# Values of the second cross attention made during the state-space layer, rows token-major, and the residual gate made in place

### What is the reference?

```python
x = layernorm(x + linear_attention(x))
x = layernorm(x + cross_attention_0(x, ctx, bias, mask))
x = layernorm(x + mixture_of_experts(x))
x = layernorm(x + _L1_attn_ref(x, ...))          # state-space layer
x = layernorm(x + _L1_xattn_ref(x, ctx, ctx, ...))
x = layernorm(x + ternary_ffn(x))

def _L1_attn_ref(x, ...):            # E = 256 channels, N = 16 states, K = 4 taps
    xc, xr = split(x @ W_in + b_in)
    xr = silu(xr)                                  # the residual gate
    xc = silu(causal_conv(xc, conv_w) + conv_b)
    dt, Bm, Cm = split(xc @ x_proj_w)
    delta = softplus(dt @ dt_proj_w + dt_bias)
    # per token: h = exp(delta * A) * h + (delta * xc) * Bm;  y = sum over states of h * Cm
    y = selective_scan(xc, delta, A, Bm, Cm, D_param)
    return (y * xr) @ W_out + b_out

def _L1_xattn_ref(query, key, value, ...):         # 16 heads of 64
    q, k, v = query @ Wq + bq, key @ Wk + bk, value @ Wv + bv
    attn = softmax(einsum('bqhd,bkhd->bhqk', q, k) / 8)
    out = einsum('bhqk,bkhd->bqhd', attn, v).reshape(b, sq, 1024) @ Wo + bo + query
    return layernorm(out) * ln_gamma + ln_beta
```

### Which lines change?

The 156 units of the second cross attention's values are made in the state-space layer: ten in each group, in the same front banks, at the places listed in `places` (the state after which PE makes a unit, the bank, the state at which ACT takes it). ACT copies a unit to one of three stages, and SP stores it at once as rows by token, 512 columns long. The cross attention only loads the values, all heads of a token side by side; so the columns of `c_p` change their order from head-major to token-major, which gives one DVE write, one DVE reduction and the POOL multiplication another access pattern over the same elements. The keys are made in other places of a step. The residual gate is made in `res_gate` itself, without `res_sig`, and at state 5 instead of state 0. Some folding of weights before the first group goes to other PSUM banks and another order.

```diff
+        places = ((1, 0, 3), (3, 0, 5), (6, 0, 8), (6, 1, 8), (7, 1, 9), (10, 0, 12), (13, 0, 15), (13, 1, 15),
+                  (14, 1, 16), (15, 1, 17))
...
             for g in range(NG):
                 load_c(g, 2)
+                store_units(g, 0, 1)
                 if g + 1 < NG:
                     store_rows(g + 1)
                     load_b(g + 1, 0)
+                store_units(g, 1, 2)
+                if g + 1 < NG:
                     load_b(g + 1, 1)
+                store_units(g, 2, 4)
                 load_c(g, 3)
...
+            def store_units(g, first, stop):
+                for k in range(first, stop):
+                    unit = unit_of(g, k)
+                    if unit >= lots * parts:
+                        return
+                    j, n = unit // parts, unit % parts
+                    sp.wait_ge(lot_taken.sem, lot_taken.at(unit, 1))
+                    sp.dma_start(core.vp_dram[128 * j:128 * j + lot_width(j), 512 * n:512 * (n + 1)],
+                                 stage[0:lot_width(j), unit % stages, :]).then_inc(core.lot_out[unit % stages].sem, 16)
...
-                nc.scalar.activation(res_sig[:, :, :], res[:, :, :], ACT.Tanh, scale=0.5).then_inc(res_th.sem, 1)
+                if behind(g, 2):
+                    act.wait_ge(o_ready.sem, o_ready.at(g - 2, 1))
+                nc.scalar.activation(res_gate[:, s, :, :], res[:, :, :], ACT.Tanh, scale=0.5).then_inc(res_th.sem, 1)
...
                     decay_state(g, s, n)
-                    if n == 0 and ahead(g, 1):
+                    for made in units_at("taken", g, n):
+                        take_lot(made)
+                    if n == 5 and ahead(g, 1):
                         tanh_res(g + 1, 1 - s)
...
+            def take_lot(unit):
+                j, n = unit // parts, unit % parts
+                act.wait_ge(lot_made.sem, lot_made.at(unit, 1))
+                if unit >= stages:
+                    out = core.lot_out[unit % stages]
+                    act.wait_ge(out.sem, out.at(unit // stages, 0))
+                nc.scalar.activation(stage[0:lot_width(j), unit % stages, :], f_ps[0:lot_width(j), bank_of(unit), :],
+                                     ACT.Copy).then_inc(lot_taken.sem, 1)
...
+            def make_lot(g, unit):
...
+                nc.tensor.matmul(f_ps[0:lot_width(j), bank, :], lotT[:, j % lot_slots, 0:lot_width(j)],
+                                 wvo[:, 4 * n:4 * n + 4, :].rearrange("p h d -> p (h d)"),
+                                 start=True, stop=True).then_inc(lot_made.sem, 1)
...
+                    for unit in units_at("made", g, n):
+                        make_lot(g, unit)
...
-            plan[i] = (here[:2], here[2:cut], here[cut:])
+            plan[i] = (here[:1], here[1:2], here[2:])
...
-            def store_lot(j):
-                done = value_no[parts * j + parts - 1]
-                sp.wait_ge(front_taken.sem, front_taken.at(done, 1))
-                for b, first, stop in pieces(j):
-                    sp.dma_start(
-                        vp_dram[b, :, :].rearrange("(h s) d -> s h d", s=S2)[first - b * S2:stop - b * S2, :, :],
-                        made[first - 128 * j:stop - 128 * j, j % 2, :].rearrange("s (h d) -> s h d", d=128)
-                    ).then_inc(lot_out[j % 2].sem, 16)
...
+                own = vp_dram[i * S2:(i + 1) * S2, :].rearrange("s (h d) -> (s h) d", d=128)
...
-                whole = p[:, i % p_slots, :].rearrange("p (h s) -> p h s", s=S2)
-                nc.gpsimd.tensor_tensor(whole, whole, norm[:, i % 2, :].unsqueeze(2).broadcast_to([128, heads, S2]),
+                whole = p[:, i % p_slots, :].rearrange("p (s h) -> p s h", h=heads)
+                nc.gpsimd.tensor_tensor(whole, whole, norm[:, i % 2, :].unsqueeze(1).broadcast_to([128, S2, heads]),
...
-                    p[:, i % p_slots, :].rearrange("p (r j s) -> p r j s", r=banks, s=S2), scores,
+                    p[:, i % p_slots, :].rearrange("p (s r j) -> p r j s", r=banks, s=S2), scores,
...
-                nc.vector.tensor_reduce(norm[:, i % 2, :], p[:, i % p_slots, :].rearrange("p (h s) -> p h s", s=S2),
+                nc.vector.tensor_reduce(norm[:, i % 2, :], p[:, i % p_slots, :].rearrange("p (s h) -> p h s", s=S2),
...
-            def make_value(unit):
...
-                nc.tensor.matmul(f_ps[0:lot_width(j), mine % 2, :], lotT[:, j % lot_slots, 0:lot_width(j)],
-                                 core.w["c_wvo"][:, 4 * n:4 * n + 4, :].rearrange("p h d -> p (h d)"),
-                                 start=True, stop=True).then_inc(front_ready.sem, 1)
```

More of the change, by code:

```diff
@@ L1658, in around, with unit_of, units_at, bank_of @@
                 body(g, g % 2)
-        centre = sb("s_centre", [128, 128])
+        centre = state_aside[:, 0, 0, 0:128]
+        lots = -(-B * S2 // 128)
+        parts = 16 * 128 // 512
+        lot_slots, stages = 3, 3
+        lotT = sb("s_lotT", [128, lot_slots, 128])
+        stage = sb("s_stage", [128, stages, 512])
+        core.vp_dram = nc.dram_tensor("c_vp_scratch", [B * S2, 16 * 128], F32, kind="Internal").ap()
+        lot_in = [sig(f"s_lot_in{n}", 16) for n in range(lot_slots)]
+        core.lot_out = [sig(f"s_lot_out{n}", 16) for n in range(stages)]
+        lot_made = sig("s_lot_made")
+        lot_taken = sig("s_lot_taken")
+        places = ((1, 0, 3), (3, 0, 5), (6, 0, 8), (6, 1, 8), (7, 1, 9), (10, 0, 12), (13, 0, 15), (13, 1, 15),
+                  (14, 1, 16), (15, 1, 17))
+        def unit_of(g, k):
+            return g * len(places) + k
+        def units_at(what, g, n):
+            found = []
+            for k, (made, bank, taken) in enumerate(places):
+                at = made if what == "made" else taken
+                for group, slot in ((g, n), (g - 1, n + states)):
+                    if slot == at and 0 <= group and unit_of(group, k) < lots * parts:
+                        found.append(unit_of(group, k))
+            return sorted(found)
+        def bank_of(unit):
+            return places[unit % len(places)][1]
+        def lot_width(j):
+            return min(128, B * S2 - 128 * j)
         one_part = sb("s_one_part", [128, 8])
@@ L1726, in _, with load_lot @@
             load_b(0, 3)
+            def load_lot(j):
+                slot = lot_in[j % lot_slots]
+                if j >= lot_slots:
+                    sp.wait_ge(lot_made.sem, lot_made.at(parts * (j - lot_slots) + parts - 1, 1))
+                    sp.wait_ge(slot.sem, slot.at(j // lot_slots, 0))
+                sp.dma_start(lotT[:, j % lot_slots, 0:lot_width(j)],
+                             core.ins["ctxT"].rearrange("p a s -> p (a s)")[:, 128 * j:128 * j + lot_width(j)]
+                             ).then_inc(slot.sem, 16)
+            def store_units(g, first, stop):
[7 more added lines that the diff above has]
+                                 stage[0:lot_width(j), unit % stages, :]).then_inc(core.lot_out[unit % stages].sem, 16)
+                    if unit % parts == parts - 1 and j + lot_slots < lots:
+                        load_lot(j + lot_slots)
+            for j in range(lot_slots):
+                load_lot(j)
             for g in range(NG):
                 load_c(g, 2)
+                store_units(g, 0, 1)
                 if g + 1 < NG:
@@ L1731, in _ @@
                     load_b(g + 1, 0)
+                store_units(g, 1, 2)
+                if g + 1 < NG:
                     load_b(g + 1, 1)
+                store_units(g, 2, 4)
                 load_c(g, 3)
+                store_units(g, 4, 5)
                 if g + 1 < NG:
                     load_b(g + 1, 2)
+                store_units(g, 5, 6)
+                if g + 1 < NG:
                     load_c(g + 1, 0)
+                store_units(g, 6, 8)
+                if g + 1 < NG:
                     load_b(g + 1, 3)
+                store_units(g, 8, 9)
+                if g + 1 < NG:
                     load_c(g + 1, 1)
+                store_units(g, 9, 10)
         @block.gpsimd
@@ L1782, in gate_res @@
                 pool.wait_ge(res_open.sem, res_open.at(g, 1))
-                if behind(g, 2):
-                    pool.wait_ge(o_ready.sem, o_ready.at(g - 2, 1))
-                nc.gpsimd.tensor_tensor(res_gate[:, s, :, :], res_sig[:, :, :], res[:, :, :],
+                nc.gpsimd.tensor_tensor(res_gate[:, s, :, :], res_gate[:, s, :, :], res[:, :, :],
                                         ALU.mult).then_inc(res_ready.sem, 1)
@@ L1917, in tanh_res @@
                 act.wait_ge(z_copied.sem, z_copied.at(g, 4))
-                if behind(g, 1):
-                    act.wait_ge(res_ready.sem, res_ready.at(g, 0))
-                nc.scalar.activation(res_sig[:, :, :], res[:, :, :], ACT.Tanh, scale=0.5).then_inc(res_th.sem, 1)
+                if behind(g, 2):
+                    act.wait_ge(o_ready.sem, o_ready.at(g - 2, 1))
+                nc.scalar.activation(res_gate[:, s, :, :], res[:, :, :], ACT.Tanh, scale=0.5).then_inc(res_th.sem, 1)
```

(123 more changed lines are left out.)

8 lines of the change are left out of this document (removed).

### What did one profiled run look like?

How to read it: one execution, slowest core, us unless ns; L and a number is a source line. 1 busy time by engine, 2 the same in 40 slices (tenths; PEclk the granted TensorE clock), 3 DMA queues, 4 the chain that set the end, 5 groups by cost and what they waited for, 6 DMA issues and landing times. The chain is left out here.

```text
span 3103.5 us, 43364 instructions
## 1 busy us (share of the span) xinstructions
PE 2559.1 (82%) x13058; PEld 1500.6 (48%) x13058; DVE 2281.6 (74%) x3741; ACT 1721.8 (55%) x3383; POOL 2033.9 (66%) x1801
## 2 busy tenths in 40 slices
PE   7969999899699668888888888779977976895655
PEld 5646666566466423333333333236655654664222
DVE  5979999566344599999999999946645644557887
ACT  7847777433122366566566666435544544553665
POOL 5549999477466479999999999833433433345444
PEclk9979999999899789999999999889989998998555
DMA  5911110011355343443343433324433432441000
GB/s 188 388 21 23 23 22 17 17 42 43 110 162 155 113 181 143 151 150 137 151 150 136 151 148 139 123 72 134 117 111 107 114 108 74 138 122 42 14 20 20
DMA packets 295940, 331.77 MB, mean 107 GB/s; under 512 B 44817, under 2 KB 264230, under 8 KB 274866
## 3 DMA queue, kind: packets, MB, share of 16 engines
q1 hardware_dynamic: 285058, 311.47, 31.0%
q0 software_dynamic: 9088, 16.94, 1.5%
q10 hardware_dynamic: 1584, 0.79, 0.1%
HBM read 231.45 MB, written 99.50 MB: 107 GB/s over the span
## 5 line engine op out<-in xcount | busy, mean ns | idle before, releaser
L1813 POOL TENSOR_TENSOR s_drive<-s_du,s_b_sb 128x1024 f32<-128x1024 f32 x256 | 598.7, 2353 | 32.5 <-DVE s_state_ps L2168 32.0
L2277 PE MATMUL s_y_ps<-s_read,w_ident 128*128 128x512 f32 x832 | 452.3, 674 | 154.9 <-DVE s_read L2181 154.6
L2168 DVE TENSOR_TENSOR_SCAN s_state_ps<-s_decay_ps,s_drive 128x512 f32<-128x512 f32 x416 | 486.9, 1216 | 44.0 <-ACT s_decay_ps L1966 33.8
L1966 ACT ACTIVATE s_decay_ps<-s_delta,neg_rate 128x508 f32<-128x508 f32 x512 | 345.9, 684 | 292.0 <-DVE s_state_ps L2168 241.7
L2277 PEld LDWEIGHTS s_y_ps<-s_read,w_ident 128*128 128x128 f32 x832 | 159.1, 205 | 415.1 <-DVE s_read L2181 257.4
L2617 POOL TENSOR_TENSOR c_p<-c_p,c_norm 128x1232 f32<-128x1232 f32 x64 | 143.9, 2248 | 207.1 <-DVE c_norm L2766 207.1
L2181 DVE TENSOR_TENSOR s_read<-s_state_ps,s_c_sb 128x1024 f32<-128x1024 f32 x208 | 254.8, 1225 | 7.2
L2763 DVE TENSOR_REDUCE c_norm<-c_p 128x16 f32<-128x1232 f32 x64 | 91.9, 1436 | 193.4 <-ACT c_p L2682 193.4
L2834 PE MATMUL c_f_ps<-c_ctxT,w_c_wqk 128*128 128x308 f32 x512 | 175.4, 437 | 49.4 <-ACT c_made L2668 49.2
L1421 POOL DMA_INDIRECT m_y_scratch<-e_y,e_index x156 | 152.5, 978 | 94.4 <-DVE e_y L1467 52.5
L2843 PE MATMUL c_f_ps<-w_c_wvo,c_lotT 128*128 128x512 f32 (+1 forms) x312 | 169.1, 626 | 48.8 <-ACT c_made L2668 40.9
(11 more groups left out here) (394 smaller groups left out, 6398.3 us busy)
## 6 DMA issues: line engine op xcount, KB each, us to landing
s_b_sb<-s_bc_scratch SPq DMA_DIRECT2D x64, 1024.0 KB, 4.7
s_c_sb<-s_bc_scratch SPq DMA_DIRECT2D x64, 1024.0 KB, 4.7
c_vp<-c_vp_scratch SPq DMA_DIRECT2D x64, 576.0 KB, 4.5
m_rows_scratch<-fill SPq DMA_DIRECT2D x33, 1040.0 KB, 27.0
c_vp_scratch<-c_made SPq DMA_DIRECT2D x26, 616.0 KB
e_w<-in_m_we_dram SPq DMA_DIRECT2D x39, 384.0 KB, 3.3
e_xg<-m_rows_scratch SPq DMA_DIRECT2D x39, 260.0 KB, 3.5
s_read<-m_y_scratch SPq DMA_DIRECT2D x32, 256.0 KB, 3.1
```

What stands on the lines that cost most here:

```text
L1813: nc.gpsimd.tensor_tensor(drive[:, (g * states + n) % drives, :, :], du[:, s, :, :], b_sb[:, n, :].unsqueeze(1).broadcast_to([128, halves, ...
L1966: nc.scalar.activation(decay[:, m, :, 1:], delta[:, s, m, :].rearrange("p (b t) -> p b t", t=T)[:, :, 1:], ACT.Exp, scale=core.neg_rate[:, ...
L2168: nc.vector.tensor_tensor_scan(home[:, h, :], decay[:, h, :, :].rearrange("p b t -> p (b t)"), drive[:, (g * states + n) % drives, h, :], ...
L2277: last = nc.tensor.matmul(y_ps[:, m, :], core.ident[:, :], read[:, r % deep, m, :], start=False, stop=False)
```

### What were the times without the change?

| | before |
|---|---|
| three runs, us | 3105.02, 3110.97, 3101.22 |
| median, us | 3105.02 |
| profiled execution, us | 3106.49 |
| its span, us | 3103.5 |
| PE, DVE, ACT, POOL busy, us | 2559.1, 2281.6, 1721.8, 2033.9 |
| mean granted TensorE clock (1 is full) | 0.901 |
| units of values in the cross attention | 156 |

### Did it help?

Faster: a run takes 4.1% less time than it did.

| | before | after |
|---|---|---|
| median, us | 3105.79 | 2976.41 |
| range of 8 runs each, us | 3100.61 to 3110.97 | 2973.94 to 2980.38 |
| ratio to before | | 0.9587, 95% interval 0.9576 to 0.9597 |
| span of the profiled execution, us | 3103.5 | 2978.7 |

What follows compares the result with a forecast made beforehand. It took DVE and POOL as busiest in the state-space layer and PE as the cross attention's limit. About 230 us saved there, lead-in included, and 25 lost in the layer: 3105 - 230 + 25 = 2900 us, 2845 to 2985 in 8 of 10 cases.

Steps and rivals of the forecast that it cites:

- PE sets the steps: Cross attention: PE is the limit, busy 95.0 of 100 us in a stretch without stalls, a step costing about 10 us.
- 120 us for the work: Cross attention: removing 156 value units from PE cuts a step from 10 to about 8.1 us, about 120 us over 64 steps.
- 68.5 for the waits on stores: Cross attention: ACT no longer waits for the stores of values, 68.5 us in six waits that held PE up too.
- DVE to stay under the new PE time: Cross attention: DVE's 6.4 us a step stays below PE's if reduction and c_p write keep 1.44 us on the strided pattern.
- the case that both double: Cross attention: if reduction and c_p write double, DVE binds a step at about 9.5 us; some 90 us of gain goes.
- The lead-in: Start of the cross attention, now mostly keys: should lose some 40 us.
- +25 us forecast: State-space layer: DVE waits now and then for sums or ACT, about 1.5 us a group, 25 us in all.
- PE at its limit: State-space layer: ten units want 10.8 us against about 8.6 idle PE us in a group of 58 us.
- way to end slower: Whole kernel: in-order queues lock, strided accesses cost more and the lead-in saves nothing, about 3130 us; chance of slower 0.03.
- queues that lock: State-space layer: ACT waits for late units, decays come late, loads wait behind stores; a 58 us group grows by 9, 144 us.
- 110 for the accesses: Part of the slower ending: the strided accesses cost 110 us more.

### Why was the prediction right in direction and range, and 76 us too low?

The change made the kernel faster because 156 blocks of value work left PE at the place where PE and the stores of values set the step, the steps of the second cross attention: a step fell from 11.52 to 9.25 us, 143.3 us in all, and the lead-in by 18.4 us. The state-space layer, which took the work in, grew by 31.3 us. The result, 2976.4 us against 3105.8, is smaller than forecast for one main reason. The new order of the probability columns slowed two DVE instructions from 1.44 to 2.25 us each, and DVE then became what paces the step.

- **PE sets the steps, and taking the values out shortens them: right.** The forecast was 120 us for the work plus 68.5 for the waits on stores, 188.5 in all. With the two kernels compared at equal DVE cost, that is, with the three accesses of the new kernel put back to head-major, the steps took 529.0 us against 725.9 before, a gain of 196.9 us; the keys' new places are in it. The row of waits on the stores (68.5 us in 500) was only a part: over all the steps ACT waited 90.0 us for them.
- **The forecast expected DVE to stay under the new PE time, with the reduction and the write of `c_p` at 1.44 us each on the new pattern: this is the step that failed.** The reduction took 2.245 us and the write 2.256. The forecast named the case that both double, at about 9.5 us a step (its own terms, 6.4 and twice 1.44 us, make 9.3). That 9.25 us came out is partly luck: DVE had only 8.0 us of work a step (505.4 / 63), and the rest was mostly waits, 0.9 us for the exponential and 0.2 for scores, which the forecast did not count. Only 10 times in 63 steps did DVE wait for scores from PE. With head-major accesses put back, the kernel took 2918.6 us, 57.8 less, at 8.40 us a step; with only the two on DVE put back, 2921.7. The Trainium skill, "Advanced Engine Details and Errata", section "Memory Cachelines", states that SBUF has 16-byte cachelines and that a different cacheline at every access brings a penalty. The trace agrees, with a size that only the runs show: with elements 64 bytes apart (16 heads of 4 bytes) the write took 1.57 times as long (2256 against 1441 ns). POOL's multiplication goes through the columns in memory order in both kernels, and only its factor changes with every column instead of after 77; it took 1.25 times as long (2800 against 2248 ns), off the path.
- **The cost of the pattern hung on the bound.** The same three accesses put into the kernel before made it only 9 us slower (3115.1 us), although DVE got 103 us more to do: there PE and the stores held the step at 11.5 us. A cost that hides under one bound comes out when that bound is taken away.
- **The lead-in: mis-sized.** 40 us were forecast, 18.4 came. The lead-in took 52.8 us before, so a gain of 40 would have left 12.8 us, no more than its first 16 keys alone, which PE made from 2093.1 to 2105.7 us in the kernel after. Ahead of them the last group of the layer ends and the first context is loaded (15.8 us), and behind them x is turned and scored.
- **The layer, +25 us forecast and +31.3 measured: the total about right, the reason half wrong.** The forecast saw PE at its limit, with 10.8 us of units against 8.6 idle us a group, and DVE waiting for sums or for ACT. PE's work cost nothing, and DVE's wait for sums did not grow (4.4 us before, 2.3 after); its wait for ACT did. With the units made but not copied the layer took 906.4 us, with no units at all 922.9, and with units and copies 955.4. So the layer was 16.5 us shorter with the units on PE than without them, and the 156 copies on ACT, with its waits for units and PE's waits for the copies (11.7 us), cost 49.0. ACT stood 104.3 us in its queue for units that PE had not ended, and copied for 90.6 us; DVE's wait for decays, made by the same ACT, rose from 33.8 to 63.8 us. In the kernel after this is seen where ACT takes two units at state 8, between the steps of the softplus (start, duration, engine, instruction, idle before):

```profile
1569.71 1.30 ACT L2030 ACTIVATE s_decay_ps<-s_delta,neg_rate 128x508 f32<-128x508 f32 x2
1572.47 0.60 ACT L2071 ACTIVATE s_stage<-s_f_ps 128x512 f32<-128x512 f32 x1 [1.46 <-PE s_f_ps L2322]
1573.33 0.60 ACT L2071 ACTIVATE s_stage<-s_f_ps 128x512 f32<-128x512 f32 x1 [0.26 <-PE s_f_ps L2322]
1573.82 1.05 ACT L2013 ACTIVATE s_conv_sig<-s_conv_sig 128x1024 f32<-128x1024 f32 x1
1574.77 1.29 ACT L2030 ACTIVATE s_decay_ps<-s_delta,neg_rate 128x508 f32<-128x508 f32 x2
...
1575.58 2.35 DVE L2242 TENSOR_TENSOR_SCAN s_state_ps<-s_decay_ps,s_drive 128x512 f32<-128x512 f32 x2 [1.44 <-ACT s_decay_ps L2030]
```

  ACT waits 1.46 us for the first unit, the decay behind the copies comes late, and the scan waits 1.44 us for it. Behind that decay ACT takes a third unit and has two loads of its function table of 1.28 us each, and the next scan waits 1.89 us.
- **Where the gain stopped:** forecast -188.5 (steps) - 40 (lead-in) + 25 (layer) = -203.5, taken as -205; measured -143.3 - 18.4 + 31.3 = -130.4, and +5.6 us ahead of the layer and behind the steps, -124.8 in the profiled executions. The two totals are 80.2 us apart. The access pattern is 53.6 of them in the steps and 3.0 behind the steps (57.8 by the medians of the whole kernel), the lead-in 21.6, the layer 6.3, the stretch ahead of the layer 2.6 and the rounding 1.5; the steps without the pattern gave 8.4 back. The 2.6 us are within what executions differ by: kernels that are alike up to the first scan took 1114.6 to 1121.9 us to get there.
- **The forecast's way to end slower was added up wrongly.** It took 144 us for queues that lock, 110 for the accesses and a lead-in that saves nothing, and gave 3130 us. These terms make 3105 - 188.5 + 144 + 110 = about 3170; the 40 us of the lead-in had stayed in its gain. Both causes were real, at 31.3 us for the layer and 58 for the accesses.
- **What stays open.** Making the keys before the mix brought 13.3 us (2963.2 us), so a small part of the 9.25 us step hangs on the late keys as well; no run joined this with the head-major accesses. Taking a unit one state later on ACT was not tried; that it would recover part of the 49 us is only argued. The 49 us are those of copies and waits together; no run kept the one without the other.

### What carries over to other kernels?

When work leaves the engine that paces a loop, work out the next engine's time with the layout that the move brings along, and with a measured duration for its new access pattern: here 0.81 us on each of two instructions took 58 us of the gain. Work put into "free" slots costs the engine whose queue is in order and feeds the critical one: count the copy that takes a result out of PSUM and the wait for it, not only the matmul. An experiment that puts the new layout into the old kernel shows whether a cost is small or only hidden.

### What did the runs show of the hardware?

- With more work on PE the state-space layer was shorter. With the value units left out the granted clock in the layer was 0.93, a mean of stretches at 2.4 GHz (1.00) and some at 1.2 GHz (0.50 from 1540 to 1542 us, after PE had been busy for 2.09 of 4 us), and the projection of dt took up to 1218 ns; ACT waited 34.5 us for it. With the units made on PE but not copied, which had PE busy for 835.2 of 906.4 us instead of 757.1 of 922.9, the clock was 0.99, the longest took 701 ns and the wait was 14.6 us; the layer went from 922.9 to 906.4 us. The Trainium skill, "TensorE: Matmul & The Clock Gate", section "Part 1: The HAM clock gate", says that the throttled state is the default and that activity releases it, and the trace agrees. That the clock makes up all of the 16.5 us is argued from these rows; no run changed the clock alone, and the units also bring their loads of context.
- The exponential on ACT over the same `c_p` took 1231 ns after and 1222 ns before; it runs through the columns in memory order in both. POOL's multiplication became slower by 0.55 us although its large operand is in memory order as well. There only the order of the factor changed, from one value for 77 elements to another value at every element in runs of 16; which of the two costs the time, no run separates.
